# A two-stream network on one core: bias on GpSimd, shifts' transposes moved, unread products in the last batch, other slice tables

**Trace summary.** How to read it: one execution, slowest core, us unless ns; L and a number is a source line. 1 busy time by engine, 2 the same in 40 slices (tenths; PEclk the granted TensorE clock), 3 DMA queues, 4 the chain that set the end, 5 groups by cost and what they waited for, 6 DMA issues and landing times.

```text
span 2568.6 us, 51135 instructions
## 1 busy us (share of the span) xinstructions
PE 2057.2 (80%) x20756; PEld 1172.1 (46%) x20756; DVE 1351.8 (53%) x3137; ACT 1389.1 (54%) x3603; POOL 530.4 (21%) x597
## 2 busy tenths in 40 slices
PE   4597678977797878978797868978798868977677
PEld 3143434454445634555344634555344634554434
DVE  6424474555647374555646364554637465555352
ACT  1644357653867267653767257653767257653343
POOL 2712040302212040302212040301303040301130
PEclk9698579988899789987898779997899878997877
DMA  9124500020001100020101110020100210000000
GB/s 284 54 82 145 132 19 3 1 51 10 10 2 31 21 17 3 1 51 10 10 2 21 32 17 3 1 51 10 9 2 12 41 17 3 1 14 6 1 1 5
DMA packets 129737, 75.93 MB, mean 30 GB/s; under 512 B 76067, under 2 KB 121468, under 8 KB 127454
## 3 DMA queue, kind: packets, MB, share of 16 engines
q1 hardware_dynamic: 125406, 66.34, 10.5%
q0 software_dynamic: 4096, 6.32, 2.0%
HBM read 41.55 MB, written 33.16 MB: 29 GB/s over the span
## 4 chain that ended last, share of the span: by engine, by line
PE 40%; DVE 17%; ACT 15%; issue 9%; POOL 8%; DMA 1%; POOLq 0%; DVEq 0%; SPq 0%; ACTq 0%
PE PS L1406 4%; POOL area_b L1712 4%; PE PS L1269 4%; ACT work_a L786 3%; PE PS L1419 3%; PE PS L585 3%; ACT area_b L1503 3%; POOL area_b L1720 2%; PE PS L1377 2%; PE PS L1304 2%; ACT work_a L803 2%; DVE work_a L913 2%; DVE area_b L1599 2%; PE PS L741 2%; PE PS L1339 2%
## 5 line engine op out<-in xcount | busy, mean ns | idle before, releaser
L1712 POOL TENSOR_TENSOR area_b<-area_b,tables 128x256 f32<-128x256 f32 x256 | 212.9, 851 | 830.7 <-DVE area_b L1599 830.7
L786 ACT ACTIVATE work_a<-PS,work_a 128x512 bf16<-128x512 f32 (+3 forms) x512 | 264.8, 536 | 78.8 <-DVE work_a L913 77.8
L913 DVE TENSOR_REDUCE work_a<-PS 128x2 f32<-128x1024 f32 (+3 forms) x256 | 200.7, 820 | 109.7 <-PE PS L537 109.5
L1503 ACT ACTIVATE area_b<-PS,neg_max 128x192 f32<-128x192 f32 (+1 forms) x512 | 202.2, 417 | 99.3 <-DVE neg_max L1639 76.0
L803 ACT ACTIVATE work_a<-PS 128x1024 f32<-128x1024 f32 (+1 forms) x192 | 169.4, 882 | 136.4 <-PE PS L567 135.8
L1269 PE MATMUL PS<-wqkv,area_b 128*128 128x512 f32 x384 | 200.4, 654 | 11.5 <-DVE area_b L1599 10.2
L1304 PE MATMUL PS<-area_b 64*128 64x192 f32 (+1 forms) x1024 | 158.0, 444 | 64.4 <-ACT shiftT L1489 37.0
L1726 POOL TENSOR_TENSOR rstd_b<-var_eps_b,minus_half 128x4 f32<-128x4 f32 x16 | 16.4, 1025 | 808.3 <-DVE var_eps_b L123 808.3
L585 PE MATMUL PS<-work_a 128*64 128x512 f32 (+3 forms) x1024 | 179.3, 453 | 0.0
L1304 PEld LDWEIGHTS PS<-area_b 64*128 64x128 f32 x1024 | 106.1, 256 | 116.2 <-ACT shiftT L1489 41.5
L1519 ACT ACTIVATE area_b<-PS 128x768 f32<-128x768 f32 (+1 forms) x128 | 97.4, 761 | 103.7 <-PE PS L1347 102.7
(11 more groups left out here) (319 smaller groups left out, 4209.0 us busy)
## 6 DMA issues: line engine op xcount, KB each, us to landing
work_a<-stack_d SPq DMA_DIRECT2D x32, 512.0 KB, 9.2
stack_d<-area_b SPq DMA_DIRECT2D x48, 192.0 KB, 3.1
stack_d<-area_b SPq DMA_DIRECT2D x32, 128.0 KB, 2.7
area_b<-in_L_attn_x_dram SPq DMA_DIRECT2D x4, 512.0 KB, 5.5
slots_in<-work_a SPq DMA_DIRECT2D x8, 256.0 KB, 4.3
stack_d<-work_a SPq DMA_DIRECT2D x4, 512.0 KB, 7.3
work_a<-xnT_d SPq DMA_DIRECT2D x8, 256.0 KB, 3.9
work_a<-in_L_attn_x_dram SPq DMA_DIRECT2D x8, 256.0 KB, 3.0
```

The lines of the kernel that those rows point to most:

```text
L786: nc.scalar.activation(dump0[:, n % 2 * T:n % 2 * T + (i + 1) * P], PS[:, a:a + (i + 1) * P], ACT.Exp, bias=neg_max0[:, k:k + 1], accum_ou ...
L913: nc.vector.reduce_max(neg_max0[:, 2 * g * NT + i:(2 * g + 2) * NT:NT], at[:, :, Q_AT[i]:Q_AT[i] + (i + 1) * P], AX_X, negate=True).then_i ...
L1503: nc.scalar.activation(dump2[:, n % 4 * 256:n % 4 * 256 + w], PS[:, a:a + w], ACT.Exp, bias=neg_max2[:, k:k + 1], accum_out=sums2[:, k:k + ...
L1712: nc.gpsimd.tensor_tensor(to[:, n, :, r, :], src[:, n, :, 1 - r, :], table(2 * n + 1, t)[:, 32 * r:32 * r + 32].unsqueeze(1).to_broadcast( ...
```

**Timings so far.**

| | before |
|---|---|
| median of 3 runs | 2554.92 us |
| profiled execution, its own time | 2570.71 us |
| span of the profile | 2568.6 us |
| TensorE products, busy | 2057.2 us (80%) |
| ScalarE, busy | 1389.1 us (54%) |
| VectorE, busy | 1351.8 us (53%) |
| GpSimd, busy | 530.4 us (21%) |
| mean granted TensorE clock | 0.858 |

**Task.**

```python
def _layer(x, wqkv, qs, ksc, wo, lg, lb, w1, b1, w2, b2):
    h = shift_token(x)                      # the upper 64 features come from the token before
    q, k, v = split(h @ wqkv)               # 8 heads of 64
    q, k = l2norm(q) * qs, l2norm(k) * ksc
    q, k = rotary_xpos(q, k)
    o = local_attention(q, k, v)            # windows of 64: own window and the one before
    x = x + o @ wo
    h = layernorm(shift_token(x)) * lg + lb
    a, g = split(h @ w1 + b1)
    return x + (a * gelu(g)) @ w2 + b2
```

**Patch.**

- b2 lies on all 128 partitions. GpSimd adds it to y after the layer norm's root; the ones-row product before the last product is gone, and VectorE's addition of that product waits for the bias too.
- The transposes of the first half's shifts, which stood before the seventh unit's scores (m = 6), stand behind the eighth unit's, before the second pass; ScalarE's copy of them moves from ahead of the seventh unit's exponentials to ahead of the eighth's.
- In the last batch TensorE issues products of ident16 with causal16, 128 by 512 in bf16, into bank 0, which nobody reads, before its waits.
- The tables of slices are others, for all five engines and for both the head and stream B.

```diff
-        b2_sb = sb("b2_sb", DEPTH * P, F32, 1)
+        b2_sb = sb("b2_sb", DEPTH * P)
...
+            def fill(n):
+
+                if b == B - 1:
+                    for _ in range(n):
+                        nc.tensor.matmul(bank(0), ident16[:, :], causal16[:, :].unsqueeze(1).to_broadcast([P, NT, P]),
+                                         start=True, stop=True)
...
             else:
+                fill(4)
                 pe.wait_ge(s["y_out"], past("y_out"))
...
             def turn(t):
+                fill(6 if t == NT - 1 else 1)
                 pe.wait_ge(s["rotated_q"], past("rotated_q", t + 1))
...
                 last.then_inc(s["turn_q"], 1)
+                fill(6 if t == NT - 1 else 1)
                 pe.wait_ge(s["rotated"], past("rotated", t + 1))
...
                     if t == 0 and l == 0:
+                        fill(4)
                         pe.wait_ge(s["hT_rows"], once("hT_rows", 1))
...
                     if t == 0 and l:
+                        fill(4)
                         pe.wait_ge(s["shift_high"], once("shift_high", 2))
...
             for m in range(8):
                 g, x = divmod(m, 2)
                 if m >= 2:
+                    fill(3)
                     pe.wait_ge(s["sum"], past("sum", 4 * (m - 1)))
-                if m == 6:
-                    shifts_T(0, 4)
-                    pe.wait_ge(s["shiftT_copied"], past("shiftT_copied", 1))
...
                     if m == 0:
+                        fill(4)
                         pe.wait_ge(s["sum"], past("sum", 28))
+                        shifts_T(0, 4)
+                        fill(3)
+                        pe.wait_ge(s["shiftT_copied"], past("shiftT_copied", 1))
...
             for t in range(NT):
+                fill(12 if t == 0 else 1)
                 pe.wait_ge(s["normed"], past("normed", t + 1))
...
+            fill(3)
             pe.wait_ge(s["h_ready"], past("h_ready", 1))
...
             for c, (start, n) in enumerate(HCH):
+                fill(2)
                 pe.wait_ge(s["glu"], past("glu", c + 1))
...
-                    if c == 0:
-                        nc.tensor.matmul(o, ones_row, b2_sb[:, l * P:(l + 1) * P], start=(t == 0),
-                                         stop=(t == 0), skip_group_check=True)
                     k = (l * 3 + c) * P
                     last = nc.tensor.matmul(o, glu[0:n, c * T + t * P:c * T + (t + 1) * P],
-                                            w2_sb[0:n, k:k + P], start=False, stop=True, skip_group_check=True)
+                                            w2_sb[0:n, k:k + P], start=(c == 0 and t == 0), stop=True,
+                                            skip_group_check=True)
...
-                if m == 6:
+                if m == 7:
                     shifts_copied(0, 4)
...
             dve.wait_ge(s["w2_mm"], past("w2_mm", 1))
+            dve.wait_ge(s["biased"], past("biased", 1))
             nc.vector.tensor_tensor(y[:, :], y[:, :], bank(6), ALU.add).then_inc(s["y_out"], 1)
...
             nc.gpsimd.tensor_tensor(rstd_b[:, :], var_eps_b[:, :], minus_half[:, 0:NT], ALU.pow).then_inc(s["rstd"], 1)
+            gp.wait_ge(s["low"], past("low", 1))
+            gp.wait_ge(s["step_mm"], past("step_mm", 1))
+            nc.gpsimd.tensor_tensor(y[:, :].rearrange("p (t f) -> p t f", f=P), y[:, :].rearrange("p (t f) -> p t f", f=P),
+                                    b2_sb[:, l * P:(l + 1) * P].unsqueeze(1).to_broadcast([P, NT, P]), ALU.add
+                                    ).then_inc(s["biased"], 1)
...
         A_AHEAD_OF_B = {
-            "tensor": (93, 93, 94, 94, 94, 94, 95, 96, 96, 100, 101, 101, 102, 102, 104, 106, 107, 107, 109, 110, 112, 113,
...
+            "tensor": (93, 93, 94, 94, 94, 94, 95, 95, 96, 100, 100, 100, 101, 102, 102, 103, 106, 106, 108, 110, 112, 113,
...
```

More of the change, by code:

```diff
@@ L388, in network @@
                    "stats moments variance rstd normed h_mm h_ready hidden gelu glu w2_mm y_out silu product final "
-                   "stored hT_rows hT_zero").split()
+                   "stored hT_rows hT_zero biased").split()
         if len(A_NAMES) + len(D_NAMES) + len(B_NAMES) > len(pool):
@@ L414, in network @@
                          moments=NT, variance=1, rstd=1, normed=NT, h_mm=1, h_ready=1, hidden=6, gelu=3, glu=3,
-                         w2_mm=1, y_out=1)
+                         w2_mm=1, y_out=1, biased=1)
         HEAD_COUNTS = dict(kept=1, x_in_0=16, x_in_1=16, x_in_2=16, x_in_3=16, loaded_first=16 * 5, loaded=16 * 43,
@@ L1690, in local_pool @@
             s, past, once = sb_, counted(PER_LAYER, b * DEPTH + l, HEAD_ENDS), counted(PER_BATCH, b, HEAD_ENDS)
+            y = ys[b % 2]
             def halves(buf, t):
@@ L1750, in network @@
                  (column[:, 0:1], mix_bias), (column[:, 1:2], onorm), (rotary[:, :], const_in[:, C_COS:C_END]),
-                 (scales_in[:, :], scales), (b2_sb[:, :], b_2.rearrange("l (o n) -> o (l n)", o=1)),
+                 (scales_in[:, :], scales), (b2_sb[:, :], b_2.rearrange("l (o n) -> o (l n)", o=1).to_broadcast([P, DEPTH * P])),
                  (ln_sb[:, 0:DEPTH], ln_g), (ln_sb[:, DEPTH:2 * DEPTH], ln_b)]
@@ L2218, in network @@
         A_AHEAD_OF_HEAD = {
[L2219 to L2226, removed]
-                76),
@@ L2228, in network @@
[L2228 to L2233, removed]
+            "tensor": (0, 0, 0, 0, 0, 0, 0, 0, 0, 0, 0, 0, 11, 42, 42, 42, 42, 42, 43, 43, 43, 43,
+                43, 43, 43, 43, 44, 44, 45, 45, 47, 47, 47, 47, 47, 48, 48, 49, 50, 52, 53, 65, 68, 71,
+                74),
@@ new lines, in network @@
+            "scalar": (0, 0, 0, 0, 0, 0, 0, 0, 0, 0, 0, 0, 11, 39, 41, 41, 41, 42, 42, 42, 42, 42,
+                42, 42, 43, 43, 43, 43, 43, 46, 46, 46, 46, 46, 47, 48, 50, 51, 51, 54, 54, 66, 71, 74,
+                76),
+            "vector": (0, 0, 0, 0, 0, 0, 0, 0, 0, 0, 0, 0, 6, 36, 36, 38, 40, 40, 41, 41, 41, 41,
+                41, 41, 42, 42, 43, 43, 43, 43, 44, 45, 45, 45, 46, 46, 46, 50, 50, 50, 54, 72, 72, 73,
+                76),
+            "gpsimd": (0, 0, 0, 0, 0, 0, 0, 0, 0, 0, 0, 0, 4, 10, 11, 16, 23, 23, 23, 23, 23, 23,
+                23, 24, 32, 33, 37, 37, 41, 47, 47, 47, 52, 52, 52, 52, 52, 52, 52, 52, 53, 53, 53, 53,
+                53),
@@ L2234, in network @@
+            "sync": (0, 0, 0, 0, 0, 0, 0, 0, 0, 0, 0, 4, 7, 39, 39, 39, 39, 39, 40, 43, 43, 49,
+                50, 51, 51, 51, 51, 52, 52, 57, 57, 57, 58, 58, 62, 62, 62, 62, 62, 62, 62, 75, 76, 80,
+                86),
         }
         A_AHEAD_OF_B = {
-            "tensor": (93, 93, 94, 94, 94, 94, 95, 96, 96, 100, 101, 101, 102, 102, 104, 106, 107, 107, 109, 110, 112, 113,
-                115, 116, 118, 119, 120, 122, 123, 129, 132, 133, 133, 133, 135, 138, 140, 144, 145, 145, 147, 147, 149, 149,
-                150, 151, 152, 154, 154, 157, 158, 158, 160, 164, 165, 165, 165, 165, 165, 165, 165, 165, 165, 166, 167, 167,
+            "tensor": (93, 93, 94, 94, 94, 94, 95, 95, 96, 100, 100, 100, 101, 102, 102, 103, 106, 106, 108, 110, 112, 113,
+                115, 116, 118, 120, 120, 122, 123, 126, 127, 128, 128, 128, 129, 135, 135, 141, 142, 144, 147, 147, 149, 149,
+                149, 151, 151, 153, 155, 157, 158, 158, 158, 159, 159, 159, 159, 160, 160, 164, 166, 167, 167, 168, 168, 169,
+                169, 169),
@@ L2239, in network @@
+            "scalar": (76, 77, 88, 88, 93, 94, 94, 95, 95, 99, 100, 100, 101, 101, 102, 104, 106, 107, 108, 110, 111, 112,
+                114, 115, 118, 119, 120, 120, 123, 126, 127, 127, 127, 131, 132, 135, 139, 141, 142, 145, 147, 149, 149, 149,
+                150, 151, 151, 156, 158, 158, 159, 159, 159, 159, 159, 164, 164, 165, 165, 165, 166, 166, 166, 166, 168, 168,
                 168, 169),
-            "scalar": (77, 83, 83, 93, 94, 94, 95, 95, 96, 99, 100, 101, 102, 102, 104, 106, 106, 107, 108, 109, 111, 113,
-                114, 115, 117, 118, 122, 122, 126, 129, 132, 132, 132, 133, 137, 138, 142, 144, 144, 145, 147, 150, 150, 150,
-                151, 152, 152, 156, 158, 159, 159, 159, 159, 163, 164, 165, 165, 165, 165, 165, 165, 165, 165, 166, 167, 167,
+            "vector": (93, 93, 93, 93, 93, 94, 94, 95, 96, 99, 100, 100, 101, 101, 102, 103, 106, 107, 108, 111, 112, 114,
+                118, 119, 119, 119, 120, 122, 124, 124, 124, 125, 127, 128, 129, 134, 137, 141, 142, 143, 145, 148, 148, 149,
+                151, 151, 152, 155, 156, 157, 158, 158, 158, 161, 161, 163, 164, 165, 165, 165, 166, 167, 167, 168, 168, 168,
@@ L2243, in network @@
                 168, 169),
[L2244 to L2255, removed]
+            "gpsimd": (77, 77, 89, 89, 89, 89, 90, 91, 91, 92, 92, 92, 93, 94, 94, 94, 99, 101, 105, 105, 105, 105,
+                105, 105, 106, 107, 107, 107, 111, 111, 114, 115, 123, 123, 123, 123, 123, 127, 132, 133, 133, 133, 133, 133,
```

(6 more changed lines are left out.)

**After the run.** New time over old: 0.9878, so faster.

The changed kernel takes 2528.57 us (median of 4 runs, 2515.53 to 2536.11) against 2554.63 us for the kernel before; the ratio over the runs is 0.9878, 95% interval 0.9855 to 0.9901 (the two medians alone give 0.9898, which lies inside it). So the gain is 26 us by the medians and 31 us by the ratio. The profiled execution took 2530.67 us, its span is 2528.9 us.

What follows compares the result with a forecast made beforehand. TensorE was taken to set the pace, busy 242 of 290 us before the tail; 10 us shifts, 16 bias, 10 unread products and zero tables sum to 36 us, to 2519, a little kept back: 2522 us, range 2488 to 2553.

Steps and rivals of the forecast that it cites:

- the moved transposes: TensorE's wait before the seventh unit's scores for ScalarE's copy of the shifts: 21 us of idleness go, half counted, 10 us.
- the bias: The ones-row product's 128 passes hold TensorE 48 us; a third counted as gain, 16 us.
- the unread products: Last batch's two layers: at clock 0.95 TensorE's work takes 20 us less; half hidden by other engines' waits, 10 us.
- the tables: Other orders of the streams can give or cost some 15 us; no profile row, so counted zero.
- others wait too: Reason for counting only half of the 21 us of TensorE idleness at the shifts' copy: 10 us.
- has room: The bias addition on GpSimd falls into the feed-forward part, where that engine has room; busy 57 of 290 us.
- The feared slow end: ScalarE idles before the eighth unit's exponentials, 2.3 us in 16 layers, and new tables shift TensorE's waits: 2575 us; slower 0.13.

**Why the prediction was right in direction and size, and wrong in its terms.**

The forecast was 2522 us: 10 us from the moved transposes, 16 us from the bias, 10 us from the unread products and nothing from the tables, 36 us in all with a little kept back. Measured were 2528.57 us, 26 us less than before by the medians and 31 us by the ratio. That the total was near is partly luck: the move was counted too low and the bias, as it was made, too high.

**The moved transposes are the main cause.** TensorE stood still before the seventh unit's scores until ScalarE had copied the transposed shifts, 37.0 us in 16 layers; in the changed kernel its wait for the copy is 12.6 us. With this part alone undone the changed kernel takes 2560.3 us and its ratio to the kernel before is 1.0024 (0.9878 as changed): the whole gain is gone, some 37 us by ratios, and the other three parts without it gain nothing. By the traces undoing it costs 25.8 us in the seven woven batches and 5.7 us in the last. With this part alone done the kernel before runs at 0.9946, some 14 us faster, and the wait is 10.8 us.

The prediction found 21 us of idleness that go (24.4 us went) and counted half, 10 us, since "others wait too". For the move alone that was about right: 14 us came of 26 us of waiting, and TensorE waited longer elsewhere, for example 60.6 us instead of 48.9 us for stream A's exponentials in the woven batches. For the change as a whole that step was mis-sized: there undoing the move costs more than the whole wait. The prediction added up its parts as if each were worth the same with and without the others, and that is the step that failed here; what ties the move to the other parts was not measured and stays open.

**The bias brought nothing that shows.** Sixteen us were counted for the product with the row of ones, a third of the 48 us for which it held TensorE. With the product back and GpSimd's addition gone, the kernel takes 2527.2 us, ratio 0.9897, not clear of 0.9878. The step that failed is the one on GpSimd: it "has room" (57 of 290 us busy), so the addition was taken as free. The engine was idle, but its addition starts just before VectorE's normalising passes (0.06 us in the last batch's first layer), which the layer's chain waits for, and the first pass then takes 1.28 to 1.31 us instead of 0.34 us. With the addition alone made to wait for those passes the kernel takes 2507.9 us, ratio 0.9799. So the collision costs 0.0079, some 20 us (17.7 us by the two traces). The product's removal without the collision is worth 0.9897 less 0.9799, some 25 us, by ratios, but the spans of the two traces differ by 8 us only; whether it is more or less than the 16 us counted stays open. The Trainium skill's page "SBUF — State Buffer", section "SBUF: two separate sides", says that VectorE, in an instruction that runs in a two-port mode or has two SBUF inputs, shares a pair of ports with GpSimd, that whichever starts first holds it for its whole instruction, and that the other blocks entirely. The trace agrees with such a block: in the last batch's first layer GpSimd's addition runs from 2417.38 us for 1.26 us, and the first of the passes, begun at 2417.44 us, takes 1.28 us and ends 0.08 us behind it. In which mode VectorE's passes run, no row here shows.

**The unread products did about what was counted, in their stretch.** Ten us were forecast. Without them the last batch's stretch is 204.2 us instead of 194.6 us, and the granted clock over it 0.81 instead of 0.97; by the ratios of the whole kernel they are worth 0.0033, some 8 us, within the noise. The page "TensorE: Matmul & The Clock Gate" of the Trainium skill, section "What's actually happening", says that the throttled state is the default and that activity lifts it. The trace agrees: eight score products behind a wait take 1.44 us without the unread products and 0.82 us with them.

**The tables were rightly counted as zero.** With the old tables in the changed kernel the time is 2521.5 us, ratio 0.9871 against 0.9878. The feared slow end, ScalarE idle through transposes and copy for some 2.3 us in each of 16 layers and 2575 us in all, did not come. ScalarE's wait before the copy is there, 7.7 us in all, and 27.0 us with the old tables; in neither case did the kernel take longer for it, and the second pass's wait for the copy is 12.6 us in all, a third of the old one.

By ratios the four parts, each undone, add up to 37 + 5 + 8 - 2 = 48 us, against 31 us for the whole change, with intervals of some 6 us to either side on each; the attribution to the parts is only as sharp as that.

**What to carry to other kernels.**

An engine that issues two streams in one order stops both while it waits. What it brings to take such a wait away depends on what else waits: here 14 us of 26 us when it was done alone, and some 37 us when it was undone in the changed kernel. So measure a part both ways before you put a number on it. Work moved to an idle engine isn't free if it starts together with an instruction on the critical chain of VectorE; look at what runs in that very microsecond, not at the share of busy time, and try one semaphore between them. Where waits lower TensorE's granted clock, products that nobody reads can hold it up (0.97 instead of 0.81 here), if they fit into the waits.

**What the hardware showed unexpectedly.**

A GpSimd addition of 128x512 f32 that begins 0.06 us ahead of a 128x128 f32 scale-and-shift on VectorE stretches that from 0.34 to 1.28 us, and to between 1.28 and 1.31 us in all 16 layers; its end follows the addition's by 0.08 us. The three passes behind it stay at their usual duration (2.05 us for four, against 1.11 us without the addition). Moved apart by one wait, both are at their own durations (1.27 us for the addition, 1.11 us for the four passes), and the kernel is 0.8% faster (ratio 0.9799 instead of 0.9878).
